# Layer norm ahead of the first block maximum, its tiles on three engines, and one block's low part on GpSimd, in a two-layer graph kernel

**Profiler page.** How to read it: one execution, slowest core, us unless ns; L and a number is a source line. 1 busy time by engine, 2 the same in 40 slices (tenths; PEclk the granted TensorE clock), 3 DMA queues, 4 the chain that set the end, 5 groups by cost and what they waited for, 6 DMA issues and landing times.

```text
span 93.4 us, 3108 instructions; the slowest of 8 cores (92.1 to 93.4 us)
## 1 busy us (share of the span) xinstructions
PE 86.1 (92%) x1272; PEld 73.7 (79%) x1272; DVE 57.3 (61%) x228; ACT 40.0 (43%) x84; POOL 21.0 (23%) x52
## 2 busy tenths in 40 slices
PE   0798889899996999999999999999999999999990
PEld 0232456888873999999999849868999999999990
DVE  2006888999977956798989856413496095504211
ACT  4200298997745920164102279489264063300000
POOL 3000314447500399840002008124000000000000
PEclk9999999999999999999999999999999999999999
DMA  0929999981000000000000000000000000000331
GB/s 2 252 114 341 321 323 310 336 300 42 7 0 0 0 7 0 0 11 0 0 11 0 0 0 11 0 0 0 7 0 0 7 0 0 7 0 0 88 90 54
DMA packets 3326, 6.16 MB, mean 66 GB/s; under 512 B 368, under 2 KB 1648, under 8 KB 3312
## 3 DMA queue, kind: packets, MB, share of 16 engines
q1 hardware_dynamic: 3168, 5.70, 20.8%
q10 hardware_dynamic: 144, 0.26, 0.7%
HBM read 5.44 MB, written 0.52 MB: 64 GB/s over the span
## 4 chain that ended last, share of the span: by engine, by line
PE 70%; DVE 16%; DMA 8%; ACT 2%; issue 1%; DVEq 0%; ACTq 0%
DVE ATl L777 9%; PE psW L532 9%; PE psW L535 8%; PE psW L533 8%; DMA x_in<-in_x_dram 8%; PE psT L535 5%; PE psT L533 5%; PE psT L532 5%; PE psY L532 4%; PE psY L535 4%; PE psY L533 4%; DVE bn L706 2%; PE psY L547 2%; PE psW L409 2%; DVE gmax L760 2%; PE psY L553 1%
## 5 line engine op out<-in xcount | busy, mean ns | idle before, releaser
L532 PE MATMUL psW<-Zh,ATh 128*128 128x128 f16 x132 | 24.0, 219 | 0.0
L535 PE MATMUL psW<-Zl,ATh 128*128 128x128 f16 x132 | 24.0, 219 | 0.0
L533 PE MATMUL psW<-Zh,ATl 128*128 128x128 f16 x132 | 24.0, 219 | 0.0
L532 PEld LDWEIGHTS psW<-Zh,ATh 128*128 128x128 f16 x132 | 12.9, 98 | 0.1
L535 PEld LDWEIGHTS psW<-Zl,ATh 128*128 128x128 f16 x132 | 12.9, 98 | 0.1
L533 PEld LDWEIGHTS psW<-Zh,ATl 128*128 128x128 f16 x132 | 12.9, 98 | 0.0
L474 PE MATMUL psW<-idle_src,ident_bf 128*128 128x512 bf16 x30 | 10.1, 476 | 3.0 <-ACT ident_bf L346 3.0
L533 PE MATMUL psT<-Zh,ATl 128*128 128x128 f16 x72 | 12.5, 219 | 0.0
L535 PE MATMUL psT<-Zl,ATh 128*128 128x128 f16 x72 | 12.5, 219 | 0.0
L532 PE MATMUL psT<-Zh,ATh 128*128 128x128 f16 x72 | 12.5, 219 | 0.0
L777 DVE SCALAR_TENSOR_TENSOR ATl<-A,scale,ATh 128x640 f16<-128x640 f32 (+3 forms) x16 | 12.0, 758 | 0.0
(11 more groups left out here) (194 smaller groups left out, 207.6 us busy)
## 6 DMA issues: line engine op xcount, KB each, us to landing
A<-in_adj_dram SPq DMA_DIRECT2D x6, 512.0 KB, 10.5
A<-in_adj_dram SPq DMA_DIRECT2D x4, 256.0 KB, 12.8
out_dram<-result SPq DMA_DIRECT2D x8, 64.0 KB, 1.6
w_in<-in_L_gnn_weight_dram SPq DMA_DIRECT2D x1, 448.0 KB, 15.0
x_in<-in_x_dram ACTq DMA_DIRECT2D x1, 256.0 KB, 7.3
x_in<-in_x_dram SPq DMA_DIRECT2D x1, 256.0 KB, 7.1
w_in<-in_L_gnn_Ws_dram SPq DMA_DIRECT2D x1, 192.0 KB, 8.2
bias_b<-in_L_gnn_bias_dram SPq DMA_DIRECT2D x1, 64.0 KB, 14.7
```

What stands on the lines that cost most here:

```text
L532: nc.tensor.matmul(y_tile(p, t), h, z[:, k, :], start=first, stop=False)
L533: nc.tensor.matmul(y_tile(p, t), l, z[:, k, :], start=False, stop=False)
L535: last = nc.tensor.matmul(y_tile(p, t), h, zl[:, k, :], start=False, stop=(k == M - 1 and (p != 2 or t % 2 == 1)))
```

**Starting point.**

- time, median of 3 runs: 94.85 us (94.65 to 94.89)
- profiled execution, its own time: 95.12 us
- span of its slowest core, core 4: 93.4 us (cores 92.1 to 93.4)
- busy in the span: TensorE, VectorE, ScalarE, GpSimd: 86.1, 57.3, 40.0, 21.0 us
- granted TensorE clock: 1.0 of full speed on every core (0.999 on core 4)
- `root_in` (all degrees are there), core 4: at 27.27 us
- first state product, core 4: at 29.52 us

**Computes.**

```python
h = relu(layernorm(x))                       # x: (8, 1024, 128), per core (1024, 128)
x = x + L0(h, adj, Ws, bias)                 # Chebyshev, K = 3
h = relu(layernorm(x))
x = x + L1(h, adj, adj, weight_1)            # powers 1 to 3 of adj, both graphs the same

def L0(x, adj, Ws, bias):
    A = adj * (1 - eye); deg = A.sum(axis=1)
    dinv = where(deg > 0, 1 / sqrt(deg), 0)
    L = -(dinv[:, None] * A * dinv[None, :])
    Tx0 = x; out = Tx0 @ Ws[0]
    Tx1 = L @ Tx0; out += Tx1 @ Ws[1]
    Tx2 = 2 * L @ Tx1 - Tx0; out += Tx2 @ Ws[2]
    return out + bias

def L1(x, adj0, adj1, w):                    # x_k = adj^k x, k = 0..3
    return sum of x_k @ w[:, :, k] (the two graphs' weights added)
```

**Patch.**

- The second half of x is loaded by SyncE's queue, like the first, and no longer by ScalarE's.
- VectorE computes the norm factors ahead of block 0's maximum; before, they followed block 0's scale.
- The eight tiles are normalised by ScalarE (0, 1), GpSimd (2 to 4) and VectorE (5 to 7); before, by VectorE (0 to 2) and ScalarE (3 to 7). ScalarE does its two ahead of block 0's high part. VectorE moves the first transposed half out of PSUM, ScalarE the second.
- TensorE transposes both halves ahead of block 1's Gram product; the weight products follow early, spread over the loop, and no second product is left between the first state products.
- ScalarE moves the first products out during the loop, after blocks 2 and 4, and no longer behind block 7.
- Block 5's low part, its two pieces on VectorE before, is made on GpSimd by a tensor_scalar into a new float32 tile `A32s` and a tensor_tensor, between the diagonals of block 4 and the mask of block 7's diagonal.

```diff
+XN_ACT, XN_POOL, XN_DVE = (0, 1), (2, 3, 4), (5, 6, 7)
+POOLED = 5
+        A32s = sb("A32s", [P, M, P])
...
+        def lo_made(engine, r):
+            if r == POOLED:
+                engine.wait_ge(at_lo_pool, 1)
+            else:
+                engine.wait_ge(at_lo, r + 1 if r < POOLED else r)
 # SyncE
-            sp.dma_start(x_in[:, 0:Q, :], x[:, 0:Q, :]).then_inc(x_landed[0], 16)
+            for a in range(2):
+                sp.dma_start(x_in[:, tiles(a).start:tiles(a).stop, :],
+                             x[:, tiles(a).start:tiles(a).stop, :]).then_inc(x_landed[a], 16)
 # GpSimd
+            pool.wait_ge(ln_shift, 1)
+            for t in XN_POOL:
+                nc.gpsimd.tensor_scalar(xn[:, t, :], x_in[:, t, :], rstd[:, t:t + 1], shift[:, t:t + 1],
+                                        ALU.mult, ALU.add).then_inc(xn_pool, 1)
             pool.wait_ge(w0_landed, 16)
...
-            for r in range(M - 1):
+            for r in range(POOLED):
                 zero_hi(r)
-                if r == M - 3:
-                    pool.wait_ge(adj_landed[M - 1], 16)
-                    zero_diagonal(A32z[:, :], A32[:, M - 1, M - 1, :], zeroed)
                 zero_lo(r)
+            pool.wait_ge(adj_landed[POOLED], 16)
+            pool.wait_ge(scaled, batch_of(POOLED) + 1)
+            nc.gpsimd.tensor_scalar(A32s[:, :, :], A32[:, POOLED, :, :], scale[:, POOLED:POOLED + 1], 1.0, ALU.mult,
+                                    ALU.mult).then_inc(pool_scaled, 1)
+            pool.wait_ge(pool_scaled, 1)
+            pool.wait_ge(at_hi, POOLED + 1)
+            nc.gpsimd.tensor_tensor(ATl[:, POOLED, :, :], A32s[:, :, :], ATh[:, POOLED, :, :],
+                                    ALU.subtract).then_inc(at_lo_pool, 1)
+            pool.wait_ge(adj_landed[M - 1], 16)
+            zero_diagonal(A32z[:, :], A32[:, M - 1, M - 1, :], zeroed)
+            zero_hi(POOLED)
+            zero_lo(POOLED)
+            zero_hi(M - 2)
+            zero_lo(M - 2)
 # ScalarE
-            act.dma_start(x_in[:, Q:M, :], x[:, Q:M, :]).then_inc(x_landed[1], 16)
...
             deviation(0, slice(0, M))
+            normalise(0, x_in, XN_ACT)
             adjacency_hi(0)
-            normalise(0, x_in, range(3, 6))
+            transposed(psW[3])
             adjacency_hi(1)
-            transposed(0, psW[2])
             adjacency_hi(2)
-            normalise(0, x_in, range(6, 7))
+            g_to_sbuf(0)
             adjacency_hi(3)
-            normalise(0, x_in, range(7, M))
             adjacency_hi(4)
-            transposed(1, psW[3])
+            g_to_sbuf(1)
             adjacency_hi(5)
             adjacency_hi(6)
             adjacency_hi(7)
-            g_to_sbuf(0)
-            g_to_sbuf(1)
             last_diagonal_hi()
 # TensorE
             batch_total(0)
-            keep_clock_up(psW[0], 4)
+            keep_clock_up(psW[0], 3)
+            pe.wait_ge(xn_act, len(XN_ACT))
+            pe.wait_ge(xn_pool, 2)
+            norm_transposes(0, psW[2])
+            pe.wait_ge(xn_pool, len(XN_POOL))
+            pe.wait_ge(xn_first, 1)
+            norm_transposes(1, psW[3])
             adjacency_gram(1)
-            keep_clock_up(psW[0], 3)
-            batch_total(1)
-            pe.wait_ge(xn_first, 1)
-            pe.wait_ge(xn_act, 1)
-            norm_transposes(0, psW[2])
-            keep_clock_up(psW[0], 1)
-            adjacency_gram(2)
-            keep_clock_up(psW[0], 2)
-            batch_total(2)
-            keep_clock_up(psW[0], 2)
             pe.wait_ge(w0_ready, 2)
             first_products(0)
-            adjacency_gram(3)
-            split_degrees(0)
-            batch_total(3)
             first_products(1)
-            adjacency_gram(4)
-            split_degrees(1)
-            batch_total(4)
+            batch_total(1)
             first_products(2)
             first_products(3)
+            adjacency_gram(2)
+            second_product(0)
+            batch_total(2)
+            split_degrees(0)
...
             adjacency_gram(6)
             gram_of([wcat[0][:, i, :] for i in range(NB[0])], gram_bank(M)).then_inc(gram, 1)
-            split_degrees(3)
             batch_total(6)
-            second_product(0)
+            split_degrees(4)
+            second_product(4)
             adjacency_gram(7)
-            split_degrees(4)
-            first_products(4)
+            second_product(5).then_inc(hw_done, 1)
             batch_total(7)
...
-            second_product(6)
-
-            for t in (0, 1):
-                product(0, t, [0])
             second_product(7).then_inc(hw_done, 1)
-            for k in range(1, M):
+
+            for k in range(M):
                 for t in (0, 1):
                     product(0, t, [k])
 # VectorE
             norm_variance(range(M), statistics)
+            norm_factors(0, slice(0, M))
             batch_maximum(0)
             dve.wait_ge(consts, 7)
             batch_scale(0)
-            norm_factors(0, slice(0, M))
             dve.wait_ge(ln_shift, 1)
-            normalise(x_in, range(0, 3), xn_first)
+            normalise(x_in, XN_DVE, xn_first)
+            dve.wait_ge(xT_done, 1)
+            nc.vector.tensor_scalar(hT[:, half(0)], psW[2][:, :], 0.0, 1 / H_SCALE, ALU.max, ALU.mult).then_inc(hT_first, 1)
             batch_maximum(1)
...
             batch_scale(6)
-            adjacency_lo_head(5)
             batch_maximum(7)
-            adjacency_lo_rest(5)
             batch_scale(7)
             adjacency_lo_head(6)
             adjacency_lo_rest(6)
```

More of the change, by code:

```diff
@@ L141, in build @@
         (w0_landed, w1_landed, bias_landed, out_landed, consts, ident_made, dve_step, w0_ready, w1_ready,
-         gram, gram_max, total, scaled, zeroed, at_hi, at_lo, at_lo_head, at_lo_last, zd_hi, zd_lo, diag_hi, diag_lo,
-         ln_var, ln_sd, ln_shift, xn_first, xn_act, xn_pool, xn_dve, xT_done, hT_hi, hT_lo,
+         gram, gram_max, total, scaled, zeroed, at_hi, at_lo, at_lo_head, at_lo_last, pool_scaled, at_lo_pool, zd_hi, zd_lo, diag_hi, diag_lo,
+         ln_var, ln_sd, ln_shift, xn_first, xn_act, xn_pool, xn_dve, xT_done, hT_first, hT_hi, hT_lo,
          w_hi, w_lo, w1_scaled, g_done, hw_done, hw_copied, g_copied, degrees, root_in_ready, root_ready, f_col, f_sum, z_scale,
@@ L147, in build @@
          result_made) = (sem(n) for n in """w0_landed w1_landed bias_landed out_landed consts ident_made dve_step w0_ready
-         w1_ready gram gram_max total scaled zeroed at_hi at_lo at_lo_head at_lo_last zd_hi zd_lo diag_hi diag_lo
-         ln_var ln_sd ln_shift xn_first xn_act xn_pool xn_dve xT_done hT_hi hT_lo
+         w1_ready gram gram_max total scaled zeroed at_hi at_lo at_lo_head at_lo_last pool_scaled at_lo_pool zd_hi zd_lo diag_hi diag_lo
+         ln_var ln_sd ln_shift xn_first xn_act xn_pool xn_dve xT_done hT_first hT_hi hT_lo
          w_hi w_lo w1_scaled g_done hw_done hw_copied g_copied degrees root_in_ready root_ready f_col f_sum z_scale
@@ L239, in zero_lo @@
             def zero_lo(r):
-                pool.wait_ge(at_lo_head, r + 1)
+                if r == POOLED:
+                    pool.wait_ge(at_lo_pool, 1)
+                else:
+                    pool.wait_ge(at_lo_head, r + 1 if r < POOLED else r)
                 zero_diagonal(AZl[:, r, :], ATl[:, r, r, :], zd_lo)
+            pool.wait_ge(ln_shift, 1)
+            for t in XN_POOL:
+                nc.gpsimd.tensor_scalar(xn[:, t, :], x_in[:, t, :], rstd[:, t:t + 1], shift[:, t:t + 1],
+                                        ALU.mult, ALU.add).then_inc(xn_pool, 1)
             pool.wait_ge(w0_landed, 16)
@@ L306, in last_diagonal_hi, with transposed @@
                                      scale=scale[:, slot(r):slot(r) + 1]).then_inc(diag_hi, 1)
-            def transposed(call, ps):
-                act.wait_ge(xT_done, call + 1)
-                nc.scalar.activation(hT[:, half(call)], ps[:, :], ACT.Relu, scale=1 / H_SCALE).then_inc(hT_hi, 1)
+            def transposed(ps):
+                act.wait_ge(xT_done, 2)
+                nc.scalar.activation(hT[:, half(1)], ps[:, :], ACT.Relu, scale=1 / H_SCALE).then_inc(hT_hi, 1)
             def transposed_hi(call, ps):
@@ L445, in state_weights @@
             def state_weights(out_ps, t, blocks):
-                pe.wait_ge(hT_hi, t // Q + 1)
+                pe.wait_ge((hT_first, hT_hi)[t // Q], 1)
                 return nc.tensor.matmul(out_ps, hT[:, node_tile(t)], wcat[0][:, blocks, :].rearrange("p k o -> p (k o)"),
@@ L464, in split_degrees @@
                 nc.tensor.matmul(deg_ps[:, r:r + 1], AZl[:, r, :], ones_16[:, :], start=False, stop=False)
-                pe.wait_ge(at_lo, r + 1)
+                lo_made(pe, r)
                 for k in others:
@@ L480, in second_product @@
             def second_product(t):
+                if t >= 2:
+                    pe.wait_ge(hT_hi, 1)
                 return state_weights(HW_BANKS[t // 2][:, t % 2 * 2 * F:(t % 2 + 1) * 2 * F], t, slice(1, 3))
```

(56 more changed lines are left out.)

**Effect.** The edit cost 5.7% of the run time.

| | before | after |
|---|---|---|
| time, median | 94.78 us (94.65 to 94.89, 4 runs) | 100.14 us (99.80 to 100.49, 4 runs) |
| ratio | | 1.0566, 95% interval 1.0525 to 1.0608 |
| profiled execution: its time, span of its slowest core | 95.12, 93.4 us | 100.49, 98.8 us (core 6) |
| granted TensorE clock, mean of a core's span | 1.0 | 0.930 to 0.965 |
| mean of the 8 cores: maximum of block 2 | 13.86 us | 13.72 us |

A forecast was written before the change was run, and what follows sets the result against it. VectorE was taken to pace the adjacency-block loop until the first state product, then TensorE runs back to back. Terms: -0.3 - 0.5 + 0.6 - 0.45 = -0.65 us, giving 94.2 us, range 93.2 to 95.5.

The forecast's parts named there:

- VectorE paces the loop: Loop over the eight adjacency blocks: VectorE's per-block maximum, scale byte and two-piece low part set the end until the first state product.
- a second product, 0.49 us: Last second weight product, on the chain between the first state products, goes into an earlier wait; counted as -0.45 us.
- ends about when VectorE wants the diagonal: GpSimd's block 5 low part, started after block 4's diagonal, was to finish about when VectorE needs block 7's zeroed diagonal.
- a price of 0.6 us: GpSimd's added work, with block 7's diagonal and later masks queued behind it, takes back perhaps 0.6 us.
- a gain of 0.5 us: Block 5's low part leaving VectorE frees about 1.4 us; only about 0.5 us comes forward, as block 7's maximum awaits TensorE.
- The pair's own length: GpSimd's tensor_scalar plus tensor_tensor for block 5's low part: estimated 3.5 to 4 us, at most 6 us.
- the norm factors went into a wait: Norm factors move into VectorE's wait for the first Gram product, 2.98 us on core 3; their five operations take about 1 us.
- The gain by the third maximum: Early norm factors and x in one queue, against the second Gram product behind eight transposes: net gain 0.3 us.
- The strongest way to a slower time: GpSimd's pair takes its full 6 us, the last degrees come 2 us late, time 96.0 us; slower overall had chance 0.30.

**Why the prediction was wrong.**

Forecast were 94.2 us (93.2 to 95.5), faster. Measured were 100.14 us against 94.78 us. The causes are two delays of the degrees, each introduced by one part of the change, and a fall of TensorE's clock. Runs with each part alone show all three; what lets the clock fall is shown in part.

**The main cause of the loss: the degrees come 3.4 us later** (mean of the cores 30.06 us, before 26.62 us), and the first state needs all of them. With filler products that hold the clock up, the changed kernel still took 98.51 us, so 3.7 us of the 5.4 us are these delays, and 1.6 us are the clock. With the clock held, TensorE's new order alone made 97.39 us, GpSimd's part alone 97.1 us, and without either, as long as the clock stayed up, the time was that of before (ratio 1.0015). By the ratios to the kernel before, run beside each, the two parts cost 2.9 and 2.6 us alone and 3.8 us together, as each hides a part of the other. Of the 2.9 us some 0.3 us are the fillers' own time, so neither part is clearly the larger.

**Step that failed first: "VectorE paces the loop", carried over to the new kernel.** It was true before. The prediction read TensorE's new order for what became free at its end (a second product, 0.49 us) and not for what it made TensorE wait for inside the loop. The degree sums of a block, which need its low part, now stand ahead of the Gram product of the block three further on; before, they stood behind it. Low part, degree sums, second product, Gram product and maximum became one ring, in which VectorE, too, waits (0.56 us for a Gram product in each round). The maxima lay 2.24 us apart, before 1.68 us. With the degree sums moved one block later the distance was 1.89 us, and with the old order 1.64 us. The last maximum came 2.6 us late by this, at full clock too.

**Step that failed second: GpSimd's work "ends about when VectorE wants the diagonal", at a price of 0.6 us, for a gain of 0.5 us.** The pair's own length was estimated well: 3.5 to 4 us against 1.50 + 2.12 = 3.62 us. Gain and price were mis-sized. With the clock held and the old order VectorE began on the next block's low part 0.2 us earlier and not 0.5 us; under the new order nothing came forward. And the degrees came 2.4 us later, not 0.1 us. That has two parts. The first was named in the prediction, but not priced: behind the pair five masks queue (0.88 + 0.60 + 0.29 + 0.34 + 1.14 us, 3.0 us from the pair's end to that of the last), and TensorE needs the one of block 5 ahead of all that follows in its program. In the changed kernel it stood still for it, 1.65 to 2.38 us on five cores. With the clock held and the old order, this put the degrees 1.1 us further behind VectorE's last low part. The second was left out: the two engines were taken as independent. They were not: in that run a low piece of VectorE took 2.37 us while GpSimd's tensor_tensor ran, and 0.87 us otherwise, so VectorE, relieved of 1.4 us of work, was done with the last low part 1.3 us later. In the changed kernel itself the piece met less of the tensor_tensor and took 0.92 to 1.68 us, because the ring had made VectorE late.

The Trainium skill, in "SBUF — State Buffer", section "SBUF: two separate sides", describes this as a port pair that the two engines share under an exclusive lock, held for a whole instruction, also where a VectorE operation has two inputs in SBUF and GpSimd reads from SBUF. The trace agrees: VectorE's piece ended 0.7 us behind GpSimd's instruction, a little less than its own length of 0.87 us, and was not slowed in proportion. The masks that ran beside VectorE's large low parts took 0.60 and 1.14 us, the others of the same type 0.29 and 0.34 us.

**Not seen at all: the clock.** In the kernel before it was at full speed throughout, and the prediction said nothing of it. After, it was at 2.4 GHz until 23 to 29 us, depending on the core, then at 1.2 GHz until 35 to 38 us on all eight cores, on three with a return of 3.4 us between. TensorE had been busy 3.45 us of 4.3 us ahead of the fall on one core (before, 4.28 us of the same 4.3 us), and stood still for GpSimd only after it. So it was on seven cores: they fell at 23 to 24 us, and from 14 us on TensorE had not been idle for more than 0.4 us at a stretch. The eighth fell at the end of its wait of 2.4 us for GpSimd. It cost little ahead of the degrees, which GpSimd held up anyway, and some 2 us in the first state product, whose matmuls stood 107 ns apart and not 56 ns. Fillers in the waits brought 100.14 us down to 98.51 us. The last weight product had kept TensorE busy up to 28.8 us before; spent early, it left TensorE waiting with less to do. Even with GpSimd's part undone and the degree sums later, the clock fell on every core and the time was 97.75 us. That kernel also lacked nine of the 30 fillers of before, and no run says whether these or the early weight products matter more. Under the old order with GpSimd's part kept, a wait of 2.1 to 2.3 us for the mask had the same effect, and the time was 99.93 us. And with both parts undone and one filler less than before, the clock fell on one to three cores in seven of eleven executions.

"TensorE: Matmul & The Clock Gate" of the Trainium skill, section "What's actually happening", says that the low clock is the array's default and that activity releases it. What the fillers did agrees with that.

**The steps that held.** With x in one queue VectorE could begin on the late core's x at 4.26 us and not at 7.93 us, and the norm factors went into a wait. The gain by the third maximum was 0.14 us on the mean of the cores, forecast were 0.3 us. With everything else undone, three fillers added and the clock up, the degrees came 0.36 us earlier, but a like amount was lost behind them: from the first state's scale to the end 65.12 us, before 64.80 us. In the traces 0.3 us of it appears at the first copy of the second layer's weight products out of PSUM (0.78 us behind the start of the last two matmuls of the product, before 0.48 us, one core); why is open. The second product taken out from between the state products was worth its 0.49 us there, and 0.3 us in the end: 64.79 us with the new order and the clock held, 65.12 us with the old.

The strongest way to a slower time was named: GpSimd, with the last degrees 2 us late and 96.0 us. GpSimd's part alone at full clock did put them 2.4 us late, but for a reason that was not given, as the pair did not take 6 us. How it adds up with the ring of TensorE's order and with the clock was missed.

**What to carry to other kernels.**

When work moves forward in an in-order engine, follow one whole round of the loop through all engines in the new program order, and ask which wait it now passes on. Work that leaves a busy engine is only gone if the engine that gets it does not stand in its way, and if nothing short queues behind it. Late independent matmuls and fillers can be what keeps the clock up: ask what stands in their place before moving them or leaving them out, and look at several executions, since the clock can stay up in one and fall in the next.

**What the runs showed of the hardware that was not expected.**

- GpSimd's tensor_tensor on 1024 elements held a VectorE operation with two SBUF inputs for about 1.5 us (2.37 us against 0.87 us), and GpSimd's 128-element float16 masks beside such operations took up to 1.14 us against 0.29 us.
- At 1024 elements GpSimd's tensor_scalar took 1.50 us and its tensor_tensor 2.12 us; at 128 elements 0.30 and 0.45 us. Eight times the elements took five times as long.
- The low clock came at different times on the eight cores of one execution (in the changed kernel at 23 to 29 us) and lasted from 3.4 to 13.7 us. On seven cores no idle stretch of TensorE over 0.4 us stood ahead of it. A kernel whose ratio was 1.0015 had it on one to three cores in 7 of 11 executions.
